# The first pass of a three-pass loop written out on two engines, with the weight splits placed between its copies and sums

**Trace summary.** The page is one execution under the profiler, slowest core; times in us unless marked ns, Lnnn a source line. Parts: engine busy times, 40 slices in busy tenths (PEclk is TensorE's granted clock), DMA queues, the critical chain, the costliest instruction groups (busy, mean ns, idle before and its releaser), DMA issues.

```text
span 178.7 us, 4319 instructions
## 1 busy us (share of the span) xinstructions
PE 163.7 (92%) x1797; PEld 126.9 (71%) x1797; DVE 87.7 (49%) x183; ACT 51.5 (29%) x79; POOL 102.9 (58%) x111
## 2 busy tenths in 40 slices
PE   6899997996999929999999999999999999999982
PEld 5745434785867617877888787688887878878981
DVE  2614139899976982246452222745330564522322
ACT  0043273819514802112222122212222221201113
POOL 2777777777777777777777777777776000000000
PEclk9999999999999999999999999999999999999998
DMA  2999999658778883222362223225222000000000
GB/s 42 240 252 240 288 371 348 226 173 259 196 268 291 202 250 62 50 58 49 61 167 54 55 48 56 47 59 168 52 55 48 15 0 0 0 0 0 0 4 0
DMA packets 9879, 21.25 MB, mean 119 GB/s; under 512 B 2943, under 2 KB 4486, under 8 KB 9868
## 3 DMA queue, kind: packets, MB, share of 16 engines
q1 hardware_dynamic: 6146, 13.31, 23.1%
q0 software_dynamic: 3488, 7.30, 18.5%
q10 hardware_dynamic: 234, 0.48, 1.2%
HBM read 19.51 MB, written 1.57 MB: 118 GB/s over the span
## 4 chain that ended last, share of the span: by engine, by line
PE 80%; DVE 14%; ACT 3%; issue 2%; POOL 0%; DVEq 0%; POOLq 0%
PE sum_ps L719 24%; PE gram_ps L719 13%; DVE w_lo L487 7%; PE turn_ps L748 5%; PE gram_ps L704 5%; PE feat_ps L692 5%; PE sum_ps L919 5%; PE sum_ps L729 4%; PE sum_ps L730 3%; PE sum_ps L735 3%; PE sum_ps L909 2%; PE gram_ps L909 2%; PE feat_ps L873 2%; PE turn_ps L873 1%; ACT pair_hi L405 1%
## 5 line engine op out<-in xcount | busy, mean ns | idle before, releaser
L284 POOL DMA_INDIRECT gathered<-in_L_rec_emb_tables,rows x104 | 101.0, 972 | 31.9 <-issue 30.8
L719 PE MATMUL sum_ps<-w_hi,h_hi 128*128 128x512 f32 (+1 forms) x72 | 29.8, 414 | 0.7 <-DVE h_lo L528 0.7
L410 ACT ACTIVATE h_hi<-turn_ps 128x512 fp32r<-128x512 f32 (+1 forms) x21 | 12.2, 579 | 58.9 <-PE turn_ps L748 58.9
L719 PE MATMUL sum_ps<-w_hi,h_lo 128*128 128x512 f32 (+1 forms) x72 | 27.5, 382 | 0.0
L719 PE MATMUL sum_ps<-w_lo,h_hi 128*128 128x512 f32 (+1 forms) x72 | 27.4, 380 | 0.0
L487 DVE TENSOR_TENSOR w_lo<-w_raw,w_hi 128x256 fp32r<-128x256 f32 (+1 forms) x68 | 23.6, 417 | 3.9 <-ACT w_hi L377 3.9
L528 DVE SCALAR_TENSOR_TENSOR h_lo<-turn_ps,h_hi 128x512 fp32r<-128x512 f32 (+1 forms) x21 | 14.0, 664 | 19.6 <-ACT h_hi L410 19.6
L377 ACT ACTIVATE w_hi<-w_raw 128x1024 fp32r<-128x1024 f32 (+1 forms) x17 | 16.8, 1052 | 4.9 <-DMA w_raw<-in_L_rec_tw 4.9
L719 PE MATMUL gram_ps<-w_hi,h_hi 128*128 128x512 f32 (+1 forms) x48 | 17.1, 357 | 0.1
L522 DVE TENSOR_TENSOR sums<-sum_ps,b 128x512 f32<-128x512 f32 x8 | 5.5, 690 | 23.3 <-PE sum_ps L719 23.3
L719 PE MATMUL gram_ps<-w_hi,h_lo 128*128 128x512 f32 (+1 forms) x48 | 16.6, 346 | 0.1
(11 more groups left out here) (89 smaller groups left out, 197.8 us busy)
## 6 DMA issues: line engine op xcount, KB each, us to landing
w_raw<-in_L_rec_tw SPq DMA_DIRECT2D x4, 1024.0 KB, 7.4
w_raw<-in_L_rec_tw SPq DMA_DIRECT2D x6, 512.0 KB, 5.4
gathered<-in_L_rec_emb_tables,rows POOLq DMA_INDIRECT x104, 3.6
xpart<-xpart_dram SPq DMA_DIRECT2D x3, 512.0 KB
b<-in_L_rec_tb SPq DMA_DIRECT2D x2, 512.0 KB, 13.1
xpart_dram<-share_stage SPq DMA_DIRECT2D x2, 512.0 KB, 3.8
bw1s<-in_L_rec_bw SPq DMA_DIRECT2D x1, 512.0 KB
xpart_dram<-sums SPq DMA_DIRECT2D x1, 512.0 KB, 2.6
```

Source lines behind the costliest of these rows:

```text
L284: pool.indirect_dma_start(out=gat[:, k, :], out_offset=None, in_=all_rows, in_offset=bass.IndirectOffsetOnAxis(ap=rows[:, col:col + 1], ax ...
L410: act.activation(dst, turn_ps[half][:, 0:width].rearrange("p (k b) -> p k b", b=P), ACT.Relu).then_inc(turn_hi[half], 1)
L719: m = pe.matmul(dst, h[part == 2][:, k, :], w[part == 1][:, k, cols], start=step == 0, stop=step == 3 * count - 1)
```

**Old kernel.**

- median of 3 runs: 180.79 us (180.7 to 183.25)
- the profiled execution: time, span: 180.51 us, 178.7 us
- granted TensorE clock, mean: 0.997 of full
- TensorE matmul busy: 163.7 us, 92% of the span
- VectorE busy: 87.7 us, 49%
- ScalarE busy: 51.5 us, 29%
- chain that ended last: TensorE 80%, VectorE 14%, ScalarE 3%

**Reference program.**

```python
for w, b in bot_params:                       # 13 -> 512 -> 256 -> 128
    x = relu(x @ w + b)
feats = tables[t][indices[t]]                 # 26 tables of 12500 x 128, gathered
T = concat([x[None], feats]).transpose(1, 0, 2)      # 27 vectors of 128 for each sample
Z = einsum('bie,bje->bij', T, T)
x = concat([x, Z[:, TRIU_I, TRIU_J]])         # 128 + 351 values
for i, (w, b) in enumerate(top_params):       # 479 -> 1024 -> 1024 -> 512 -> 256 -> 1
    x = x @ w + b
    x = sigmoid(x) if last else relu(x)
```

**Patch.** On ScalarE and VectorE the first of the loop's three passes is written out, and the splits of `w3` and `w4` stand between its copies and sums. TensorE waits for the four pieces of `w3` one by one. The block transposes cover each column once, and ScalarE copies the 13 wrapped columns. `pair_hi` is written in two pieces. In `first_alone` the turn of the first half stands one row block earlier. For the last chunk, `b3` comes into the fourth layer by a product with a row of ones, and VectorE's addition is left out.

```diff
             def pairs(c):
+                act.wait_ge(pairs_read, 2 * c)
                 act.wait_ge(blocks_turned, 2 * c + 1)
+                act.activation(both[:, NF:WRAP, :], both[:, 0:ND, :], ACT.Copy).then_inc(blocks_wrapped, 1)
+                act.wait_ge(blocks_turned, 2 * c + 2)
                 act.activation(prs[:, 0:JA, :], skewed(0, JA), ACT.Copy).then_inc(pairs_read, 1)
                 act.wait_ge(pairs_turned, c + 1)
-                act.activation(rh[:, :, :], gram_ps[1][0:PK, 0:3 * P].rearrange("p (t b) -> p t b", t=3),
-                               ACT.Copy).then_inc(pair_hi, 1)
+                for first, end in ((0, 1), (1, 3)):
+                    act.activation(rh[:, first:end, :],
+                                   gram_ps[1][0:PK, first * P:end * P].rearrange("p (t b) -> p t b", b=P),
+                                   ACT.Copy).then_inc(pair_hi, 1)
...
             cut(W3 + 1)
+            bottom_feature(1)
+            features(1, 0)
             cut(W3 + 2)
             cut(W3 + 3)
+            features(1, 2)
+            relu_hi(h2h[:, 0:4, :], 0, 2)
             cut(W4)
-
-            with act.Fori(0, CHUNKS - 1) as c:
+            features(1, 4)
+            gram_out(1)
...
+            with act.Fori(1, CHUNKS - 1) as c:
...
-                for first_column, count in ((0, NF), (NF, ND)):
-                    dve.transpose(both[:, first_column:first_column + count, :],
-                                  zs[:, 0:count, :]).then_inc(blocks_turned, 1)
+                for first, end in ((0, ND), (ND, NF)):
+                    dve.transpose(both[:, first:end, :], zs[:, first:end, :]).then_inc(blocks_turned, 1)
+                dve.wait_ge(blocks_wrapped, c + 1)
                 dve.wait_ge(blocks_turned, 2 * c + 2)
                 dve.tensor_copy(prs[:, JA:NF, :], skewed(JA, NF)).then_inc(pairs_read, 1)
...
             def last_layer(c):
                 dve.wait_ge(fourth_full, c + 1)
-                dve.tensor_tensor(sums3[:, 0:n4], gram_ps[1][:, 0:n4], b3[:, :], ALU.add).then_inc(fourth_read, 1)
-                dve.wait_ge(fourth_read, c + 1)
-                last = isinstance(c, int)
+                last = isinstance(c, int) and c == CHUNKS - 1
+                if not last:
+                    dve.tensor_tensor(sums3[:, 0:n4], gram_ps[1][:, 0:n4], b3[:, :], ALU.add).then_inc(fourth_read, 1)
+                    dve.wait_ge(fourth_read, c + 1)
                 dot = logit[:, c:c + 1] if last else dotc[:, :]
-                dve.scalar_tensor_tensor(out=sums3[:, n4:2 * n4], in0=sums3[:, 0:n4], scalar=0.0,
+                fourth = gram_ps[1][:, 0:n4] if last else sums3[:, 0:n4]
+                dve.scalar_tensor_tensor(out=sums3[:, n4:2 * n4], in0=fourth, scalar=0.0,
...
             cut(W2 + 7)
+            features(1, 1)
             cut(W3)
-            cut(W3 + 1)
+            dve.wait_ge(b1_in, DMA)
+            add_bias(0, 2, b1[:, 0:BANK])
+            cut(W3 + 1, 0, 2)
+            relu_lo(h2l[:, 0:4, :], h2h[:, 0:4, :], 0, 2)
+            features(1, 3)
+            cut(W3 + 1, 2, 4)
             cut(W3 + 2)
-            cut(W3 + 3)
-            cut(W4)
-
-            with dve.Fori(0, CHUNKS - 1) as c:
+            add_bias(1, 2, b1[:, BANK:2 * BANK])
+            features(1, 5)
+            cut(W3 + 3, 0, 2)
+            features(1, 7)
+            relu_lo(h2l[:, 4:8, :], h2h[:, 4:8, :], 1, 2)
+            cut(W3 + 3, 2, 4)
+            gram_out(1)
+            turn_blocks(1)
+            cut(W4, 0, 2)
+            pairs(1)
+            third_sums(0)
+            cut(W4, 2, 4)
...
+            with dve.Fori(1, CHUNKS - 1) as c:
                 features(c + 1, 1)
-                dve.wait_ge(b1_in, DMA)
...
             def first_alone(c):
-                pe.wait_ge(pair_hi, c + 1)
-                first_with_hi(0)
+                first_with_hi(0, 0, 3, c)
                 pe.wait_ge(pair_lo, c + 1)
                 first_with_lo(0)
-                first_with_hi(1)
+                first_with_hi(1, 0, 2)
                 pe.wait_ge(sum_read[0], CHUNKS + 2 * c + 1)
                 turn(0, sums[:, 0:BANK], 2 * c)
+                first_with_hi(1, 2, 3)
                 first_with_lo(1)
...
+            def begin_fourth_with_bias():
+                pe.wait_ge(ones_ready, 1)
+                pe.wait_ge(tail_in, 3 * DMA)
+                pe.wait_ge(fourth_read, CHUNKS - 1)
+                pe.matmul(gram_ps[1][:, 0:n4], ones[:, :], b3[0:1, :], start=True, stop=False)
...
             third_half(1, 18, 24).then_inc(third_full, 1)
+            begin_fourth_with_bias()
             pe.wait_ge(third_read, CHUNKS + 1)
             turn(0, sums3[:, HALF3:2 * HALF3], 2 * CHUNKS, 2)
             pe.wait_ge(turn_lo[1], 1 + 3 * CHUNKS)
-            fourth_steps(0, 3 * K3 // 2)
+            fourth_steps(0, 3 * K3 // 2, True)
```

More of the change, by code:

```diff
@@ L127, in dlrm_program @@
         ends, _ = new("table_ends", [n_tab, 2])
+        ones, _ = new("ones", [1, P])
         dotc, _ = new("dotc", [P, 1])
@@ L208, in dlrm_program @@
         gram_act, gram_dve = sem("gram_act"), sem("gram_dve")
+        blocks_wrapped = sem("gram_blocks_wrapped")
+        ones_ready = sem("ones_ready")
         blocks_turned, pairs_read, pairs_turned = sem("gram_blocks_turned"), sem("pairs_read"), sem("pairs_turned")
@@ L262, in _ @@
             pool.memset(ident[:, :], 0.0).then_inc(ident_step, 1)
+            pool.memset(ones[:, :], 1.0).then_inc(ones_ready, 1)
             pool.wait_ge(ident_step, 1)
@@ L451, in _ @@
             cut(W3 + 1)
+            bottom_feature(1)
+            features(1, 0)
             cut(W3 + 2)
             cut(W3 + 3)
+            features(1, 2)
+            relu_hi(h2h[:, 0:4, :], 0, 2)
             cut(W4)
-            with act.Fori(0, CHUNKS - 1) as c:
+            features(1, 4)
+            gram_out(1)
+            relu_hi(h2h[:, 4:8, :], 1, 2)
+            features(1, 6)
+            pairs(1)
+            relu_hi(h3h[:, :, :], 1, 3)
+            relu_hi(h1h[:, 0:4, :], 0, 3)
+            relu_hi(h1h[:, 4:8, :], 1, 4)
+            with act.Fori(1, CHUNKS - 1) as c:
                 bottom_feature(c + 1)
@@ L514, in pairs @@
             def pairs(c):
-                dve.wait_ge(pair_hi, c + 1)
+                dve.wait_ge(pair_hi, 2 * c + 2)
                 dve.tensor_tensor(rl[:, :, :], gram_ps[1][0:PK, 0:3 * P].rearrange("p (t b) -> p t b", t=3),
@@ L612, in _ @@
             cut(W2)
-            cut(W2 + 1)
+            cut(W2 + 1, 0, 1)
             features(0, 7)
+            cut(W2 + 1, 1, 4)
             cut(W2 + 2)
@@ L633, in _ @@
             cut(W2 + 7)
+            features(1, 1)
             cut(W3)
-            cut(W3 + 1)
-            cut(W3 + 2)
-            cut(W3 + 3)
-            cut(W4)
-            with dve.Fori(0, CHUNKS - 1) as c:
+            dve.wait_ge(b1_in, DMA)
[4 more added lines that the diff above has]
+            cut(W3 + 1, 2, 4)
+            cut(W3 + 2)
+            add_bias(1, 2, b1[:, BANK:2 * BANK])
[7 more added lines that the diff above has]
+            cut(W4, 0, 2)
+            pairs(1)
+            third_sums(0)
+            cut(W4, 2, 4)
+            dve.wait_ge(xp_loaded, DMA)
+            add_bias(0, 3, xpart[:, 0:BANK])
+            relu_lo(h3l[:, :, :], h3h[:, :, :], 1, 3)
+            add_bias(1, 3, xpart[:, BANK:2 * BANK])
+            relu_lo(h1l[:, 0:4, :], h1h[:, 0:4, :], 0, 3)
+            last_layer(0)
+            relu_lo(h1l[:, 4:8, :], h1h[:, 4:8, :], 1, 4)
+            with dve.Fori(1, CHUNKS - 1) as c:
                 features(c + 1, 1)
-                dve.wait_ge(b1_in, DMA)
                 add_bias(0, 2 * c + 2, b1[:, 0:BANK])
@@ L713, in turn_pairs, with layer @@
                 m.then_inc(pairs_turned, 1)
-            def layer(dst, h, w, cols, steps, count):
+            def layer(dst, h, w, cols, steps, count, begun=False):
                 for step in steps:
@@ L719, in layer, with first_with_hi @@
                     m = pe.matmul(dst, h[part == 2][:, k, :], w[part == 1][:, k, cols],
-                                  start=step == 0, stop=step == 3 * count - 1)
+                                  start=step == 0 and not begun, stop=step == 3 * count - 1)
                 return m
             halves = [slice(0, BANK), slice(BANK, 2 * BANK)]
-            def first_with_hi(half):
-                for t in range(3):
+            def first_with_hi(half, first, end, chunk=None):
+                for t in range(first, end):
+                    if chunk is not None and t < 2:
+                        pe.wait_ge(pair_hi, 2 * chunk + t + 1)
                     w = (w1h[:, t, halves[half]], w1l[:, t, halves[half]])
@@ L769, in first_and_last @@
                 turn(1, sums3[:, :], 3 * before + 2)
-                first_with_hi(1)
+                first_with_hi(1, 0, 3)
                 first_with_lo(1)
@@ L779, in turn_first, with fourth_steps @@
                 turn(1, sums[:, BANK:2 * BANK], 3 * c)
```

(15 more changed lines are left out.)

**After the run.** Run time went down by 1.2%.

The changed kernel takes 178.72 us (median of 4 runs, 178.53 to 179.19), the kernel before 180.77 us beside it. The ratio is 0.9876, with a 95% interval of 0.9836 to 0.9916: about 2.05 us less, where 5.0 us were forecast.

A forecast was written before the change was run, and what follows sets the result against it. The prediction took TensorE as the bound, delayed by VectorE's order of work. Its terms, 3.5 us for two waits, 0.9 for chunk 0, 0.4 for the end and 0.2 for the pairs, made 5.0 us: 175.8 us, range 174.9 to 177.8.

The forecast's parts named there:

- 24 parts of splits ahead of the sum: First pass: VectorE runs these for 8.13 us before making the sum at 65.80 us; TensorE's 3.1 us wait would go.
- a 0.4 us wait for a feature copy: First pass: TensorE waits 0.4 us for a feature copy; the change was to remove this wait.
- 0.9 us in chunk 0: Chunk 0: shorter block transposes, overlapped copy, earlier first piece of the pairs and earlier turn give back 0.9 us.
- The 0.7 us wait ahead of the second layer: TensorE's wait ahead of the second layer, 0.7 us, was to go, counted within the 0.9 us for chunk 0.
- 4.4 us forecast: TensorE's lead before the first pass's last feature group: 3.5 us from two waits plus 0.9 us from chunk 0.
- both waits, 3.5 us: First pass: TensorE's waits for VectorE's sum and a feature copy both go, taking 3.5 us off the kernel's time.
- 0.4 us for the addition taken from the end: End: VectorE's 0.44 us addition leaves the chain, the product with ones fits into a wait; 0.4 us saved.
- 0.1 us in each of two passes for the pairs in two pieces: Loop: two pieces of the pairs give perhaps 0.1 us a pass, as matmuls cover the transposes; 0.2 us counted.
- The sum of 0.6 us: The forecast's 0.4 us for the end and 0.2 us for the loop's pairs, taken together.
- b1 landing late: First pass: if b1 lands just before 65.8 us, the sum cannot move and the time stays at 181.2 us.

**Why the prediction was wrong.**

The main cause of what was measured: the embedding gathers on GpSimd, one every 1.25 us and 26 a chunk, became the limit of the changed kernel. With the last group's gathers left out of chunks 1 to 3 it takes 175.68 us, 3.0 us less than the 178.72 us with them, and its profiled span is 3.5 us shorter; the kernel before, with the same omission, goes only from 181.58 to 180.12 us. A delay of 2.1 us put ahead of the gathers of chunk 1 moved the changed kernel's last gather by 2.4 us and its span by 2.3 us, to a time of 181.09 us. The kernel before took 182.47 us with that delay and 182.46 us without it; a fall of TensorE's granted clock to 0.50 from 68 to 70 us gave it more room there than the 0.6 us of its first profile, so this does not measure its margin.

Point by point:

- The prediction held that VectorE's order of work, 24 parts of splits ahead of the sum, cost TensorE 3.1 us, and that the new order ends it together with a 0.4 us wait for a feature copy. It does: both waits are gone from the trace, the sum starts at 60.85 us and not at 65.80. From the first features of the pass to the turn behind the sum TensorE's lead grew from 0.2 to 4.1 us, 3.9 us.
- It held that an earlier turn and the shorter work on the pairs give 0.9 us in chunk 0. That was too much: from the first products of the gram to the first features of the pass TensorE took 18.09 us (38.94 to 57.03) instead of 18.66 (38.58 to 57.24), 0.6 us less. The 0.7 us wait ahead of the second layer fell to 0.2 us. The block transposes fell from 1.58 to 1.14 us but started 0.60 us later, behind three parts of a split that the change had moved; the copy of the pairs then waited 0.15 us for ScalarE and TensorE 0.4 us for the pairs. Just before the last feature group of the first pass TensorE was 4.3 us ahead, against 4.4 us forecast. That the two numbers agree so well is partly luck: the two waits gave 3.9 us instead of 3.5 and the work of chunk 0 0.6 instead of 0.9, and TensorE had come 0.4 us late to chunk 0's gram, after its granted clock had been 0.52 from 9 to 22 us.
- It held that both waits, 3.5 us, and the 0.9 us would also leave the end. That is the step that failed. It followed VectorE and TensorE and never asked when the rows that TensorE turns next would be there. In the profile of before GpSimd had 104 gathers of 0.97 us with 30.8 us of gaps between them, back to back from 5.5 to 138 us. The last ones landed about 0.6 us before TensorE used them, and the changed kernel waits 1.5, 1.0 and 0.8 us for them, 3.3 us in all. With the first pass written out, its splits and waits placed as in the changed kernel and nothing else changed, the kernel took 180.91 us against 181.58 us: 0.67 us of the 3.5 us.
- It held 0.4 us for the addition taken from the end and 0.1 us in each of two passes for the pairs in two pieces, a price that no row gave. From the last feature group to the end it is 37.6 us instead of 38.2. That is 0.6 us, of which 0.2 us is what the third pass gains at the pairs (1.37 us instead of 1.58 from the start of the pair transposes to the end of the first product). The sum of 0.6 us held, for this part lies behind the gathers. Its make-up did not: what the second pass gains at the pairs lies ahead of them and is lost in the wait, and the third pass gains twice what was forecast for it.
- The danger that it named, b1 landing late, did not come: VectorE waited 0.55 us for TensorE and not for b1.

The sum with the gathers in it would have been: 0.6 us of slack, 0.5 us because the last gather was issued at 136.49 and not at 137.02 us, and 0.6 us behind it, 1.7 us of span; the medians differ by 2.05 us. The 0.5 us are an accident of how long single gathers took, and the profile of before could not have told them.

The Trainium skill, Perfetto Trace Analysis, in its section "DMA Instruction — SWDGE (GPSIMD)", says that the end of such an instruction in a trace is the end of descriptor generation (GpSimd writing the orders that the DMA engines then carry out) and not of the data movement. By that rule the trace agrees: the instruction took 0.95 us, the rows of the last gather landed 2.91 us after its start.

**What to carry to other kernels.**

Before a wait is priced at its full length, find the next resource that runs at a fixed pace beside it and compare its margin with the gain: here 26 gathers at 1.25 us make 32.5 us a chunk, slightly more than TensorE's pass of 32.0 to 32.3 us, and the margin at the last use was 0.6 us. A queue whose instructions follow one another with equal small gaps, put down to "issue", is busy, even where its busy share reads 58%. And a saving behind the last use of the slow resource (0.6 us here) reaches the end in full, one ahead of it only up to the margin.

**What the runs showed of the hardware.**

Short matmuls run slower beside gathers. The gram of a chunk is made in two halves of 128 products with 27 columns each. In the eight profiles of these kernels and their variants there are 64 such halves. The 13 beside which no gather started took 1.27 us each. The 51 beside which one or two started took 1.50 to 2.09 us. It is not a matter of how busy the DMA engines are: with memsets put on GpSimd instead of gathers a half took 1.27 us while the DMA engines were 0.43 busy, and with gathers it took 1.82 us at 0.31. By what way a gather slows these products no run shows.

The rate of the gathers is not quite steady in chunk 1. Between 42 and 51 us, in the kernel before and in the two kernels nearest to it, one gather took 1.80 to 2.04 us and another 1.50 us; in the changed kernel and its variants none of chunk 1 took over 1.27 us. That is where the 0.5 us of the changed kernel's last gather come from: its gathers of chunk 1 took 1.2 us less than before, those of chunk 2 0.5 us more. With the gathers of chunk 1 delayed by 2.11 us the kernel before had none over 1.26 us either. VectorE's order differs in that stretch, and in the kernel before the DMA engines were 0.84 busy from 40 to 45 us and 0.67 from 45 to 50 us; what makes single gathers long was not tried. The Trainium skill, SBUF — State Buffer, under "Who interferes with whom", says that VectorE in a mode with two ports holds the port pair that it shares with GpSimd for a whole instruction, and that a DMA which seems held up by VectorE is one whose descriptors GpSimd could not make meanwhile; no run here shows whether that is what happened.

Rows can also land much later than 2.9 us after a gather starts while weights are loading: with the first pass written out alone, TensorE waited 2.4 us, up to 67.90 us, for the group of tables 14 to 17 of chunk 1. By its place in GpSimd's order the last of their gathers had started at 61.13 us, 6.8 us earlier, and the DMA engines were 0.75 to 0.87 busy from 55 to 70 us. That late landing under load lengthened a wait in the first pass; it did not reach the end, as the gathers of chunks 2 and 3 still follow at their own pace.

A fall of the granted clock early in the program hardly touched the changed kernel. In its profiled execution the page shows 0.5, that is 1.2 GHz, from about 9 to 22 us, after matmuls had filled six tenths of the first two slices; in the kernel before the row showed no fall there:

```profile
PEclk9855599999999999999999999999999999999999
```

That execution, with a mean clock of 0.961, took 178.88 us; two with 1.0 took 178.55 and 178.53 us. That fits a kernel whose end hangs on the gathers: GpSimd's last gather of chunk 0 started at 37.08 us there and at 37.03 us in the kernel before.
